# A transformer block: MLP weights prepared in thirds, MLP turns among the last output products, low halves all on VectorE, one transpose for the maxima

**Profiler page.** One profiled execution on the slowest core, in us unless ns is written; L12 is line 12 of the kernel. 1 busy time (PEld: TensorE's weight loads), 2 busy tenths in 40 slices (PEclk: granted clock), 3 DMA queues, 4 the chain that ended last, 5 costly groups with the idle time before them and its releaser, 6 DMA issues.

```text
span 2168.1 us, 29587 instructions
## 1 busy us (share of the span) xinstructions
PE 2072.3 (96%) x11688; PEld 1721.8 (79%) x11688; DVE 1114.6 (51%) x1951; ACT 1030.6 (48%) x1330; POOL 464.8 (21%) x445
## 2 busy tenths in 40 slices
PE   7899999999999999999986999999999999999998
PEld 4656787787877878778754898989888888989887
DVE  4666777777777777877795232221221312222212
ACT  4465766767667676676676223231322213232311
POOL 3232333233332333323344110101010010101010
PEclk9999999999999999999997999999999999999999
DMA  8453343333443334324522302010010202020100
GB/s 267 131 166 113 107 132 127 110 123 104 131 128 108 121 107 131 128 90 124 204 87 78 131 1 77 1 57 21 11 66 1 77 1 77 1 77 1 55 1 22
DMA packets 106442, 189.55 MB, mean 87 GB/s; under 512 B 23000, under 2 KB 23000, under 8 KB 105792
## 3 DMA queue, kind: packets, MB, share of 16 engines
q1 hardware_dynamic: 102064, 173.77, 25.3%
q0 software_dynamic: 2080, 6.79, 1.1%
q10 hardware_dynamic: 2160, 7.10, 1.0%
HBM read 130.39 MB, written 56.70 MB: 86 GB/s over the span
## 4 chain that ended last, share of the span: by engine, by line
PE 78%; DVE 7%; issue 4%; DMA 4%; ACT 3%; POOL 2%; SPq 1%; ACTq 0%; POOLq 0%; DVEq 0%
PE mm L1482 30%; PE pv L1802 9%; PE pv L1650 7%; PE sct L1805 6%; PE scs L1805 6%; PE mm L1512 4%; PE mm L1544 4%; PE scs L1554 4%; PE sct L1700 3%; DMA ks<-qk_scr 2%; DVE rowneg L1163 2%; DVE e_lo L1320 1%; PE mm L469 1%; PE pv L1660 1%; SPq L508 1%
## 5 line engine op out<-in xcount | busy, mean ns | idle before, releaser
L1163 DVE TENSOR_REDUCE rowneg<-scs 128x1 f32<-128x512 f32 x512 | 346.6, 682 | 221.5 <-PE scs L1554 221.2
L1406 DVE TENSOR_TENSOR h_lo<-g_f,h_hi 128x512 fp32r<-128x512 f32 x144 | 104.5, 726 | 690.3 <-ACT h_hi L1104 690.3
L1101 ACT ACTIVATE g_f<-mm,b_sb 128x512 f32<-128x512 f32 x144 | 99.1, 688 | 671.4 <-PE mm L1482 671.4
L1037 ACT ACTIVATE e_f<-sct 128x1024 f32<-128x1024 f32 x256 | 260.4, 1017 | 125.1 <-PE sct L1700 122.2
L825 POOL TENSOR_TENSOR e_lo<-e_f,e_hi 128x512 fp32r<-128x512 f32 x128 | 169.2, 1322 | 677.4 <-ACT e_hi L1045 677.3
L1482 PE MATMUL mm<-z_hi,w_hi 128*128 128x512 f32 x720 | 285.3, 396 | 2.5 <-DVE z_lo L1313 2.0
L1482 PE MATMUL mm<-z_lo,w_hi 128*128 128x512 f32 x720 | 284.3, 395 | 0.0
L1802 PE MATMUL pv<-w_piece,h_hi 128*128 128x256 f32 x1024 | 278.9, 281 | 0.3 <-DVE h_lo L1406 0.3
L1045 ACT ACTIVATE e_hi<-e_f 128x1024 fp32r<-128x1024 f32 x256 | 270.9, 1058 | 7.1
L1320 DVE TENSOR_TENSOR e_lo<-e_f,e_hi 128x1024 fp32r<-128x1024 f32 (+1 forms) x256 | 257.8, 1007 | 9.3 <-ACT e_hi L1045 9.3
L1554 PE MATMUL scs<-ks,qs 108*128 108x512 f32 x512 | 221.7, 436 | 16.9 <-DVE rowneg L1163 11.8
(11 more groups left out here) (192 smaller groups left out, 4246.6 us busy)
## 6 DMA issues: line engine op xcount, KB each, us to landing
qk_scr<-dense SPq DMA_DIRECT2D x72, 512.0 KB, 3.1
qs<-qk_scr SPq DMA_DIRECT2D x192, 144.0 KB
ks<-qk_scr SPq DMA_DIRECT2D x192, 144.0 KB
xt<-in_x SPq DMA_DIRECT2D x32, 288.0 KB, 4.1
xn<-x SPq DMA_DIRECT2D x32, 288.0 KB, 6.6
xr<-x SPq DMA_DIRECT2D x32, 288.0 KB, 5.8
out_x<-xr SPq DMA_DIRECT2D x32, 288.0 KB, 2.1
res<-in_x SPq DMA_DIRECT2D x28, 288.0 KB, 6.5
```

The lines of the kernel that those rows point to most:

```text
L1037: act.activation(e_f[:, unit % 2, :].rearrange("p (k t) -> p k t", k=2), sct[:, :, :], ACT.Exp, scale=SCALE).then_inc(sct_free, 1)
L1163: dve.tensor_reduce(rowneg[:, t, q * HQ + i:q * HQ + i + 1], scs[:, tile % 2, :], AX_X, ALU.max, negate=True).then_inc(scs_free, 1)
L1406: dve.tensor_tensor(h_lo[:, j % 2, :], g_f[:, j % 2, :], f32(h_hi[:, j % 2, :]), ALU.subtract).then_inc(s["h_done"], 1)
```

**Starting point.**

- median of 3 runs: 2166.97 us (2166.56 to 2173.37)
- the profiled execution: 2169.91 us, span 2168.1 us
- busy, share of the span: PE 96%, PEld 79%, DVE 51%, ACT 48%, POOL 21%
- a middle batch, 872 to 1008 us: PE 132.99, DVE 105.29, ACT 95.00, POOL 44.32 us of 136
- part of the last batch, 1104 to 1136 us: PE 27.01, DVE 31.84, ACT 25.39, POOL 17.24 us of 32
- the MLP, 1440 to 1570 us: PE 129.30, DVE 34.47, ACT 36.19, POOL 8.66 us of 130

**Computes.**

```python
# B, T, D = 8, 512, 576; H = 16 heads of 36; E = 4
def _attention(y, qkv_w, qkv_b, out_w, out_b):
    qkv = y @ qkv_w + qkv_b
    q, k, v = jnp.split(qkv, 3, axis=-1)
    ...
    scores = jnp.einsum('bhqd,bhkd->bhqk', q, k) / math.sqrt(hd)
    attn = jax.nn.softmax(scores, axis=-1)
    out = jnp.einsum('bhqk,bhkd->bhqd', attn, v)
    ...
    return out @ out_w + out_b
mods = (jax.nn.silu(c) @ ada_w + ada_b)[:, None, :]
m0, m1, m2, m3, m4, m5 = jnp.split(mods, 6, axis=-1)
y = _modulate(_layer_norm(x), m0, m1)          # x * (1 + scale) + shift
x = x + m2 * _attention(y, qkv_w, qkv_b, out_w, out_b)
y = _modulate(_layer_norm(x), m3, m4)
y = jax.nn.gelu(y @ w1 + b1, approximate=True)
x = x + m5 * (y @ w2 + b2)
```

**Modification.** The maxima of four heads and four token tiles, both halves, lie as 32 columns and are turned in one transpose instead of four. VectorE makes the low half of every unit, GpSimd none. The turns and output products of the batch before are placed in other units, and an output product waits for its tail only before its last two matmuls. Normalising of the batch after next is placed partly in the next batch. The MLP's first weights are split into thirds of their columns (15 pieces of 768 columns); the first third is prepared in the last batch, two in the MLP's first batch, and GpSimd's queue issues most of their loads. The five turns for the MLP's first batch (Z) stand among the last products, with their modulation; VectorE scales the last two heads. The last transfer of maxima is issued ahead of a store and a wait for a bias load.

```diff
...
-S_UNITS = (5, 6, 10, 12, 14, 15, 18, 20, 22, 26)
+S_UNITS = (5, 8, 10, 12, 14, 15, 18, 20, 22, 26)
...
-    turns, chunks, values = (4, 5, 7, 8, 9), (11, 13, 16, 19, 23, 25, 27, 29), (17, 21, 24, 28)
+    turns, chunks, values = (4, 5, 6, 7, 9), (11, 13, 16, 19, 23, 25, 27, 29), (17, 21, 24, 28)
...
         put(5, "XT", 0)
-        put(12, "XT", 1)
-        for n, unit in enumerate((6, 7, 9, 10, 14, 15, 18, 20)):
+        put(13, "XT", 1)
+        for n, unit in enumerate((7, 8, 10, 12, 14, 15, 18, 20)):
             put(unit, "Y", n // 2, n % 2)
-        for t, unit in enumerate((3, 8, 10, 15)):
+        for t, unit in enumerate((3, 8, 12, 15)):
             put(unit, "X", t)
...
-        jobs["flush"] = [("O", t, half) for t in range(NT) for half in range(2)]
+        jobs["flush"] = [("Z", 0), ("Z", 1), ("Z", 2), ("O", 0, 0), ("O", 0, 1), ("Z", 3), ("O", 1, 0), ("O", 1, 1),
+                         ("Z", 4)] + [("O", t, half) for t in (2, 3) for half in range(2)]
...
-W1_PIECES = [(4, 0), (0, 0), (0, 1), (4, 1)] + [(k, half) for k in range(1, NK - 1) for half in range(2)]
-PIECE_UNITS = (7, 9, 10, 14, 16, 17, 19, 21, 22, 23)
-N_W1 = len(W1_PIECES)
-PIECE_CHUNKS = (1, 5, 9, 13)
-LN_NEXT = {18: (0,), 22: (1,), 25: (2,), 26: (3,)}, {29: (0,), 30: (1, 2), 31: (3,)}
+N_PARTS = 3
+PART = E // N_PARTS
+K_ORDER = (4, 0, 1, 2, 3)
+PIECE_UNITS = (9, 16, 17, 19, 21)
+PIECE_CHUNKS = {0: (("w1", 4, 1), ("w1", 0, 1)), 1: (("w1", 1, 1), ("w1", 2, 1)), 2: (("w1", 3, 1),), 3: (("w2", 1),),
+                4: (("w1", 4, 2), ("w1", 0, 2)), 5: (("w1", 1, 2), ("w1", 2, 2)), 6: (("w1", 3, 2),), 7: (("w2", 2),),
+                9: (("w2", 3),), 13: (("w2", 4),)}
+PIECES = [("w1", k, 0) for k in K_ORDER] + [("w2", 0)] + [p for j in sorted(PIECE_CHUNKS) for p in PIECE_CHUNKS[j]]
+
+
+def pieces_of(part):
+
+    return PIECES.index(("w1", K_ORDER[-1], part)) + 1
+LN_NEXT = {18: (0,), 22: (1,), 25: (2,), 26: (3,)}, {28: (0,), 30: (1,)}
+LN_LATE = {0: (2,), 2: (3,)}
 
 
...
-    rowneg = lay.tile("rowneg", [P, NT, H])
-    neg_pair = lay.tile("neg_pair", [P, NT, 2, HQ], F32R)
+    rowneg = lay.tile("rowneg", [P, H, NT])
+    neg_pair = lay.tile("neg_pair", [P, 2, HQ, NT], F32R)
     rden = lay.tile("rden", [P, NO, NT, 1])
-    negmax = lay.tile("negmax", [2 * HQ, T], F32R)
+    negmax = lay.tile("negmax", [2 * HQ * NT, P], F32R)
...
             if kind == "last":
+                neg_rows(b, 3)
                 store_res(b - 1, 3)
                 sp.wait_ge(yb_done, b * 2 * NT + 1)
                 load_m2(b)
-                neg_rows(b, 3)
...
+            for t in range(NT):
+                sp.dma_start(xr[:, t, :], x1[b, t * P:(t + 1) * P, :]).then_inc(s["xr_in"], 16)
+            if b == 0:
+                sp.wait_ge(s["w_hi"], PIECES.index(("w1", 4, 1)) + 1)
+                sp.wait_ge(s["w_lo"], PIECES.index(("w1", 4, 1)) + 1)
+                load_w1_tail(sp, 2)
+                sp.wait_ge(s["w_hi"], PIECES.index(("w1", 4, 2)) + 1)
+                sp.wait_ge(s["w_lo"], PIECES.index(("w1", 4, 2)) + 1)
             sp.dma_start(m5_sb[:, :], mods[5, b].partition_broadcast(P)).then_inc(s["m5_in"], 16)
             sp.dma_start(c5_sb[:, :], b2.partition_broadcast(P)).then_inc(s["m5_in"], 16)
-            for t in range(NT):
-                sp.dma_start(xr[:, t, :], x1[b, t * P:(t + 1) * P, :]).then_inc(s["xr_in"], 16)
...
+        def load_w1(k, part):
+            cols = slice(part * PART, (part + 1) * PART)
+            pool.dma_start(raw_w1[:, k, cols], w1[k * P:(k + 1) * P, cols]).then_inc(w1_in[part], 16)
+
...
-                if unit % 2:
-                    h = unit // 2
-                    pool.wait_ge(ehi_done, b * UN + unit + 1)
-                    pool.tensor_tensor(e_lo[:, 1, T:], e_f[:, 1, T:], f32(e_hi[:, 1, T:]), ALU.subtract
-                                       ).then_inc(elo_pool, 1)
...
+                    if unit == 4:
+                        for i in range(2):
+                            pool.wait_ge(dense_out[i], slot_writes(b, NC - 1 - i) + 16)
+                        pool.wait_ge(mm_full, uses.full(("V", 0, 1, NT - 1)))
+                        load_w1_tail(pool, 0)
+                    if unit in (5, 6, 7, 9):
+                        load_w1((5, 6, 7, 9).index(unit), 0)
+                    if unit == 12:
+                        pool.wait_ge(sems_b["w_lo"], 1)
+                        pool.wait_ge(sems_b["w_hi"], 1)
+                        load_w1_tail(pool, 1)
+                    if unit in (14, 16, 18, 20):
+                        load_w1((14, 16, 18, 20).index(unit), 1)
+                    if unit in (22, 24, 26, 28):
+                        load_w1((22, 24, 26, 28).index(unit), 2)
+                    if unit == 24:
                         scale_bias(b)
...
-                normalise_head(b, H - 2)
-                normalise_head(b, H - 1)
...
-            act.activation(negmax[:, :], mm[uses.bank(job)][0:2 * HQ, :], ACT.Copy).then_inc(neg_done, 1)
+            act.activation(negmax[:, :], mm[uses.bank(job)][0:2 * HQ * NT, 0:P], ACT.Copy).then_inc(neg_done, 1)
...
-                if kind == "last" and unit == 4:
-
-                    for i in range(2):
-                        act.wait_ge(dense_out[i], slot_writes(b, NC - 1 - i) + 16)
-                    load_w1_tail(0)
-                    for k in range(NK - 1):
-                        load_w1(k)
-                if kind == "last" and unit == 9:
-                    act.wait_ge(sems_b["w_lo"], 1)
-                    load_w1_tail(1)
                 if kind == "last" and unit in PIECE_UNITS:
                     piece_high(PIECE_UNITS.index(unit))
             if kind != "last":
                 return
             head_out(b, H - 1)
-            for k in range(NK):
-                modulate_b(0, k, k + 1)
-            for t in range(NT):
+
+            def transposed_high(t):
                 for n, (lo, hi) in enumerate(((0, 4), (4, 5))):
                     act.wait_ge(x_full, 2 * t + n + 1)
                     if t >= 2 and n == 0:
                         act.wait_ge(mm_full, uses.full(("O", t - 2, 1)))
                     act.activation(at_hi[:, t % 2, lo:hi, :], at_psum(t, n).rearrange("p (k t) -> p k t", t=P),
                                    ACT.Copy).then_inc(at_hi_done, 1)
-                if t == 1:
-                    piece_high(N_W1)
+
+            def modulate_first(k):
+                act.wait_ge(mm_full, uses.full(("Z", k)))
+                modulate_b(0, k, 0, mm[uses.bank(("Z", k))])
+
+            modulate_first(0)
+            modulate_first(1)
+            transposed_high(0)
+            transposed_high(1)
+            modulate_first(2)
+            modulate_first(3)
+            transposed_high(2)
+            modulate_first(4)
+            transposed_high(3)
+            piece_high(PIECES.index(("w2", 0)))
 
...
-                if isinstance(b, int) and b == 0 and j in PIECE_CHUNKS:
-                    piece_high(N_W1 + 1 + PIECE_CHUNKS.index(j))
+                if b == 0:
+                    for piece in PIECE_CHUNKS.get(j, ()):
+                        piece_high(PIECES.index(piece))
...
-            dve.tensor_reduce(rowneg[:, t, q * HQ + i:q * HQ + i + 1], scs[:, tile % 2, :], AX_X, ALU.max,
+            dve.tensor_reduce(rowneg[:, q * HQ + i, t:t + 1], scs[:, tile % 2, :], AX_X, ALU.max,
                               negate=True).then_inc(scs_free, 1)
...
-            dve.tensor_copy(neg_pair[:, :, 0, :], rowneg[:, :, heads]).then_inc(pair_hi, 1)
+            dve.tensor_copy(neg_pair[:, 0, :, :], rowneg[:, heads, :]).then_inc(pair_hi, 1)
             dve.wait_ge(pair_hi, count)
-            dve.tensor_tensor(neg_pair[:, :, 1, :], rowneg[:, :, heads], f32(neg_pair[:, :, 0, :]), ALU.subtract
+            dve.tensor_tensor(neg_pair[:, 1, :, :], rowneg[:, heads, :], f32(neg_pair[:, 0, :, :]), ALU.subtract
                               ).then_inc(pair_done, 1)
...
-            cols = slice(0, T if parity else 2 * T)
-            dve.tensor_tensor(e_lo[:, parity, cols], e_f[:, parity, cols], f32(e_hi[:, parity, cols]),
+            dve.tensor_tensor(e_lo[:, parity, :], e_f[:, parity, :], f32(e_hi[:, parity, :]),
                               ALU.subtract).then_inc(elo_done, 1)
 
...
+                if kind == "mid":
+                    for t in LN_LATE.get(unit, ()):
+                        normalise(b + 1, xt, rstd_done, xhat_done, t)
...
+            def scale_head(h):
+
+                dve.wait_ge(attn_done, b * H + H - 2)
+                dve.wait_ge(rden_done, b * H + h + 1)
+                dve.wait_ge(o_done, b * H + h + 1)
+                dve.tensor_tensor(attn[:, :, h * HD:(h + 1) * HD], o_sum[:, h % NO, :, :],
+                                  rden[:, h % NO, :, :].to_broadcast([P, NT, HD]), ALU.mult).then_inc(attn_done, 1)
+
             low_half(b * UN + UN - 1, 1)
             norm(b, H - 2)
-            for k in range(NK):
-                z_low(0, k)
```

(116 more changed lines are left out.)

**Outcome.** New time over old: 0.9832, so faster.

The changed kernel takes 2134.38 us (median of 4 runs, 2130.36 to 2136.18) against 2168.34 us (median of 4): 34.0 us less by the medians. The ratio of the runs is 0.9832, 95% interval [0.9815, 0.985], which is some 36 us of 2168.

What follows compares the result with a forecast made beforehand. TensorE was taken as the bound in the attention stage. Transposes, tail waits, maxima transfer, join and VectorE's extra work summed as 2167 - 10.6 - 7 - 5.5 - 13 + 7 = 2138 us, between 2118 and 2158.

Steps and rivals of the forecast that it cites:

- One transpose instead of four: Attention stage, turns of the maxima: 0.33 us saved on each of 32 sets, 10.6 us straight off TensorE.
- The waits of the output products for the turned tail: Attention stage: TensorE's 9.4 us of waits should mostly go, as the wait stands behind the first twelve products; 7 us less.
- The transfer of the last maxima rows: Attention stage: TensorE's 5.5 us wait for a transfer queued behind a bias load goes, the transfer now being ahead of it.
- The last batch's end and the join: Join of attention to MLP: 10 us less TensorE idle time and 3 us back from the clock.
- The weight pieces in the MLP: MLP's first batch: the pieces moved there fall where ScalarE and VectorE are mostly idle; no time put on them.
- VectorE's extra work: Attention stage: VectorE takes GpSimd's half, 58 us more work; waits for row maxima and low halves grow, adding 7 us.

**Why the prediction was right.**

2138 us were forecast, 2134.4 measured: inside the range, 34 us faster where 29 were expected. The main cause is that TensorE, which is busy for 96% of the span, lost work of its own in the attention batches and stood still less at their end. In the profiles, 10.3 us came off the six middle batches, 4.8 off the first, 11.6 off the last and 11.1 off the join, the stretch from the last exponential to the MLP's first product; the start and the MLP took 2.2 more. The last batch and the join, 171.0 to 148.3 us, are the main source: TensorE's idle time there fell from 36.7 to 22.0 us and its busy time from 134.3 to 126.3. No single part of the change carries it.

**One transpose instead of four: 10.6 us forecast, borne out.** TensorE is busy 133 of 136 us in a middle batch, so its saved time is saved outright. With the four put back alone, the six middle batches took 810.0 instead of 801.6 us, 1.40 each where 4 x 0.33 = 1.32 had been worked out; the runs gave 5.6 us with an uncertainty of 6 to 7.

**The waits of the output products for the turned tail: 7 us forecast, 4.1 measured (9.4 to 5.3).** The term was mis-sized, since a wait of 0.9 us a batch stays. But the moves of the jobs did more than was counted: with all the jobs in their old places, the kernel took 2141.65 us, a ratio 0.35% higher or 7.6 us, and the six middle batches 7.1 us more. The waits for the turned heads and for the row maxima shrank too.

**The transfer of the last maxima rows: 5.5 us forecast, read as one wait, but there were two.** Both are in the last batch of the kernel before:

```profile
1080.50 0.73 PE L1700 MATMUL sct<-qs,ks 110*128 110x512 f32 x2 [2.32 <-DMA qs<-negmax]
...
1143.09 1.22 PE L1700 MATMUL sct<-qs,ks 110*128 110x512 f32 x2 [3.17 <-DMA qs<-negmax]
```

Only the second, 3.2 us, is for the last rows. They were ready at 1135.92 us and issued at 1138.19, behind a store and the bias load. The first is for rows of an earlier set, issued at 1073.95, while the DMA engines were 95% busy (1072 to 1080.5 us); the new order doesn't touch it. Neither wait is in the changed kernel's trace. The order was not tried alone, so how much it gave is open.

**The last batch's end and the join: 10 us of idle time and 3 us of clock forecast, borne out.** The forecast took 1136 to 1185 us as the join; of that, 1136 to 1168 is still the end of the last batch. From the last maxima turn to the MLP's first product TensorE's idle time fell from 23.5 to 14.3 us and its busy time from 49.9 to 46.2, 12.9 us together where 13 were forecast; 11.1 of them are in the join proper, at a granted clock of 0.93 instead of 0.83. With the five turns of the MLP put together again, the join took 33.9 us instead of 29.0; so their placement gives 4.9 us and the rest comes from the scaling of the last heads on VectorE and from no weight piece standing between output products, which were not told apart.

**The last batch up to its last maxima turn: 9.8 us less, and nothing for it in the sum but a part of the 5.5.** The forecast named the weight pieces only inside the join's sum. With all pieces split in that batch it took 127.2 us instead of 119.3; VectorE worked 6.5 us longer in its first part, which took 6.6 us longer. The whole rose by 3.9 us by the runs, within their uncertainty.

**The weight pieces in the MLP: nothing forecast.** The MLP took 961.3 us against 960.0, and 962.2 to 966.1 in five variants of the changed kernel (958.9 in the kernel before with VectorE alone on the low halves). 2.2 us of it are one wait, 9 us into the MLP, for its first low half (2.5 us where it was 0.3). The pieces of the first weights are not its cause: with none of them in the MLP it was the same 2.5 us. What it comes from is open.

**VectorE's extra work: +7 us forecast, the step that failed.** The takeover of GpSimd's halves was to lengthen TensorE's waits. Its wait for low halves did grow, from 16.4 to 25.1 us, which looks like the forecast come true. It is not: with GpSimd's halves put back in the changed kernel that wait was 26.1 us, and the kernel took 2144.1 us, a ratio 0.31% higher, about 7 us more (with an uncertainty of 6 to 7) and not 7 less. The takeover alone, in the kernel before, gave a ratio of 0.9985 [0.9973, 0.9998], 3 us faster. It is not free everywhere: in that kernel, with the jobs in their old units, the six middle batches took 3.7 us more, and in the changed kernel 1.4 less; so the new places of the jobs seem to have absorbed a cost that was really there, which one profile of each doesn't prove.

The prediction priced VectorE's busy time and left out what GpSimd's work does to VectorE. The low halves cost VectorE 77.9 us more, not 58, but its splits of the maxima cost 22.5 less. The timeline of the kernel before shows why, at one such split:

```profile
560.75 1.29 POOL L825 TENSOR_TENSOR e_lo<-e_f,e_hi 128x512 fp32r<-128x512 f32 x1 [6.38 <-ACT e_hi L1045]
560.87 0.69 DVE L1163 TENSOR_REDUCE rowneg<-scs 128x1 f32<-128x512 f32 x1 [0.96 <-PE scs L1554]
...
561.60 0.48 DVE L1172 CAST neg_pair<-rowneg 128x16 fp32r<-128x16 f32 x1
562.01 1.41 POOL L800 TENSOR_TENSOR res<-res,c_sb 128x576 f32<-128x576 f32 x1
562.11 1.34 DVE L1174 TENSOR_TENSOR neg_pair<-rowneg,neg_pair 128x16 fp32r<-128x16 f32 x1
```

Two instructions of 128x16 elements that take 0.17 us when alone took 0.48 and 1.34 us, and each ended within 0.1 us of the end of the GpSimd instruction beside it (562.08 and 562.04, 563.45 and 563.42). The reduction of a score tile, which VectorE reads from PSUM, TensorE's output memory, beside the same GpSimd instruction, took its usual 0.69 us. The Trainium skill, "SBUF — State Buffer", section "SBUF: two separate sides", says that GpSimd shares a pair of ports with VectorE, for VectorE's instructions in a two-port mode or with two inputs in SBUF, and that whichever starts first holds the pair as an exclusive lock for its whole instruction; the trace agrees, with these ends. With VectorE alone on the low halves the two splits had medians of 175 to 176 ns, in the changed kernel and in the kernel before. That the collisions are what made the takeover pay in the whole is argued from this and not shown: in the last batch about half of the difference goes with a lower granted clock.

Of the waits for low halves that stay in the changed kernel, 17.7 of 25.1 us are in the last batch. The two longest have different causes:

```profile
1124.29 0.46 DVE L1156 BATCH_NORM_STATS2 stats<-xn 128x6 f32<-128x288 f32 x1 [2.38 <-DMA xn<-x]
...
1127.65 0.70 PE L1695 MATMUL pv<-e_lo,v_sb 128*74 128x512 f32 x1 [4.49 <-DVE e_lo L1349]
...
1131.96 1.41 POOL L826 TENSOR_TENSOR xt<-xt,c_sb 128x576 f32<-128x576 f32 x1
1132.01 3.70 DVE L1166 TENSOR_SCALAR xn<-xn,moments,rstd 128x576 f32<-128x576 f32 x2 [0.77 <-POOL rstd L737]
...
1133.97 1.41 POOL L826 TENSOR_TENSOR xt<-xt,c_sb 128x576 f32<-128x576 f32 x1
...
1137.13 1.14 PE L1695 MATMUL pv<-e_lo,v_sb 128*74 128x512 f32 x2 [3.80 <-DVE e_lo L1349]
```

In the first, VectorE itself stood 2.38 us for a transfer, with the low half queued behind the statistics of the next rows; no GpSimd instruction has a part in that. The second is in good part another collision: two normalisations took 3.70 us beside GpSimd's two additions where two a little later took 1.06 us, and TensorE stood 3.80 us for the low half queued behind them.

That the sum came within 4 us is partly luck, since errors of both signs offset one another. The failed step put on 7 us that did not come, and the first part of the last batch was all but left out of the gains. Against that, the tail's wait was sized 3 us too high, and the MLP took longer where nothing was put.

What stays open: undone one at a time, the five parts cost 5.6, 6.7, 2.0, 3.9 and 7.6 us by the runs, 25.8 us together and less than the 34 to 36 gained, each with some 6 to 7 us of uncertainty. By the marks, from the first maxima turn to the MLP, they cost 51 us together, more than the 37.8 gained there, so the parts overlap. And the share of the granted clock in the last batch isn't told apart from the parts that set it.

**What to carry to other kernels.**

Where an engine is full, take off its own instructions and count them in full; where it waits, count the wait that is left after the move, not the one that was there. Before pricing a move of work between VectorE and GpSimd by busy time, compare the longest and shortest durations of one small VectorE instruction, and see whether the long ones end with a GpSimd instruction: a spread of 174 to 1358 ns, as here, shows what GpSimd's work can cost it. A wait that grows after a change of several parts need not come from the part suspected; put that part back alone and see whether the wait shrinks.

**What the runs showed of the hardware.**

VectorE's instruction of 128x16 elements took from 174 to 1358 ns in the kernel before, where GpSimd made a part of the low halves, and from 174 to 190 ns in two kernels where it made none. A low half of 128x1024 elements, 1216 ns in the median of the changed kernel, took 2898 ns at its longest, beside two GpSimd instructions. TensorE's granted clock was 0.93 in a join with 3.3 us of idle time in 29.0, 0.83 in one with 10.6 in 40.1, and 1.00 in the joins of 28.7 and 28.3 us of two other kernels; in the end of the last batch, where TensorE was busy 20 to 23 of 31.5 to 36.2 us, it was 0.69 to 0.80 in all of the kernels read there. These shares mix its two levels, 1.2 and 2.4 GHz.
